# Pixels on one DMA queue and convolution weights on another, in a windowed-attention kernel on eight cores

## The chip, the cores and the metric

The kernel runs on all 8 cores of one Trainium2 chip, and every core works on its own eighth of the output. A core has five engines with instruction streams of their own: TensorE (PE, with its weight loads shown as PEld), VectorE (DVE), ScalarE (ACT), GpSimd (POOL) and SyncE (SP). Transfers between the chip's main memory and the core's own memory are done by 16 DMA engines; an instruction on SP or ACT only hands a transfer to them ("issue"). The metric is the device time in microseconds of the slowest core.

## The reference

A convolution of 8x8 pixels with stride 8 makes one vector per patch, from which keys and values come; each pixel's query attends to the 3x3 patches around its own, for 8 heads of 16 channels. Everything is in float32.

```python
pf = lax.conv_general_dilated(x, Wp, (8, 8), 'VALID', ...)      # x: (2, 128, 128, 128), Wp: (128, 128, 8, 8)
pf = gelu(batch_norm(pf + bp))                                  # (2, 128, 16, 16)
q  = conv1x1(x, Wq, bq)                                         # a query for every pixel
kv = conv1x1(pf, Wkv, bkv)                                      # a key and a value for every patch
ku, vu = unfold3(k), unfold3(v)                                 # the 3x3 patches around each patch
attn = softmax(einsum('bpqd,bpdk->bpqk', q, ku) * scale)
out  = einsum('bpqk,bpdk->bpqd', attn, vu)
return conv1x1(out, Wo, bo)
```

## The kernel before, in words

Each core owns a quadrant of one image, 8x8 patches, and loads one more row and column of patches for the windows: 9x9 = 81 patches, `CELLS`. The pixels lie in `x_sb[channel, kh, kw, patch]` and the convolution weights in `wp_sb[in channel, kh, kw, out channel]`, where (kh, kw) is the place of a pixel in its patch. Both are stored in main memory in the blocks in which they are loaded: `X_PARTS` says that the pixels come as one transfer for each kh (two halves for kh 0), 9 transfers in all, and `WP_PARTS` that the weights come as two for each kh (3 and 5 columns kw for kh 0, and 4, 2 and 2 for kh 7), 17 in all. Each transfer writes one contiguous row into each of 128 partitions. A row of pixels has 2592 bytes (1296 in kh 0), a row of weights 2048 (1536 and 2560 in kh 0, 1024 in the last two). Beside these there are `early_sb` (vectors, masks and the query matrix, 588 bytes a row) and `mats_sb` (four 128x128 matrices, 2048 bytes a row). Every transfer has a semaphore of its own.

In MB (millions of bytes), a pixel transfer of one kh is 0.332 (a half of kh 0 is 0.166), a weight transfer is 0.262 (0.197 and 0.328 in kh 0, 0.131 for the last two), `early` is 0.075 and `mats` 0.262. The sum of all is 7.19.

TensorE's order is written out by hand. It begins with 29 matmuls on constants. Then, for each kh, comes `queries(kh - 2)` (line 234, from kh 2 on; two matmuls, four rows of the profile) and the convolution's matmuls `taps(kh, n)` (line 252; 16 matmuls, 32 rows of the profile for one kh), which wait for the weights' part n and the pixels. So the order on TensorE from kh 5 on is queries 3, taps 5, queries 4, taps 6, queries 5, taps 7. After taps 7 come half of the last queries (line 244), the key and value matmuls (lines 271 and 273), and then the attention in 16-pixel-row steps, which load nothing more.

ScalarE issues two transfers, computes a square root and warms the Gelu table for the batch norm, then copies each kh's queries out (line 382), applies the Gelu (line 400) and shares the attention's work. SyncE issues all other loads, each without waiting, and later the stores (line 209).

Of the kernel before, what the change touches and what calls it, by code (L numbers as in the profile page):

```python
# [13 lines left out]
B, C, H, W = 2, 128, 128, 128  # L14
WS = 8
# [8 lines left out]
CELLS = CONV * CONV  # L24
# [40 lines left out]
def build(nc, x, wp, early, mats, out):  # L65
# [5 lines left out]
    with ExitStack() as ctx:  # L71
        def sb(name, shape):
            return ctx.enter_context(nc.sbuf_tensor(name, shape, F32))

        def sem(name):
            return ctx.enter_context(nc.semaphore(name))


        x_sb = sb("x_sb", [C, WS, WS, CELLS])
        wp_sb = sb("wp_sb", [C, WS, WS, C])  # L80
        mats_sb = sb("mats_sb", [C, 4, C])
        early_sb = sb("early_sb", [C, EARLY])
# [40 lines left out]
        x_parts, wp_parts = X_PARTS, WP_PARTS  # L123

        def block_of(flat, parts, kh, n, width):

            a, b = parts[kh][n]
            first = (kh * WS + a) * C * width
            return flat[first:first + (b - a) * C * width].rearrange("(c n) -> c n", c=C)

        x_landed = [[sem(f"x_landed{kh}_{n}") for n in range(len(x_parts[kh]))] for kh in range(WS)]
        wp_landed = [[sem(f"wp_landed{kh}_{n}") for n in range(len(wp_parts[kh]))]
                     for kh in range(WS)]
        early_landed = sem("early_landed")
# [32 lines left out]
        def vec(n):  # L167
            return vecs_sb[:, n:n + 1]
# [9 lines left out]
        def out_step_kept(s):  # L178

            return (out_kept[0], s + 1) if s < ACT_OUTS else (out_kept[1], s - ACT_OUTS + 1)  # L180

        def group_kept(s, ab):

            return out_kept[ab], ACT_OUTS + s - WHOLE_OUTS + 1 if ab == 0 else s - ACT_OUTS + 1
# [3 lines left out]
        @block.sync  # L188
        def _(sp):


            for kh in range(WS):
                for n, (a, b) in enumerate(x_parts[kh]):
                    sp.dma_start(x_sb[:, kh, a:b, :].rearrange("c w n -> c (w n)"),  # L194
                                 block_of(x, x_parts, kh, n, CELLS)).then_inc(x_landed[kh][n], 16)
                for n, (a, b) in enumerate(wp_parts[kh]):
                    if (kh, n) != (0, 0):
                        sp.dma_start(wp_sb[:, kh, a:b, :].rearrange("c w n -> c (w n)"),  # L198
                                     block_of(wp, wp_parts, kh, n, C)).then_inc(wp_landed[kh][n], 16)
            sp.dma_start(mats_sb[:, :, :], mats).then_inc(late_landed, 16)  # L200

            cols = PAIRS * TAPS
            for s in range(STEPS - 1):
                if s < WHOLE_OUTS:
                    sp.wait_ge(*out_step_kept(s))
                else:
                    for ab in range(2):
                        sp.wait_ge(*group_kept(s, ab))
                sp.dma_start(out[:, s], out_sb[:, s, :]).then_inc(out_stored, 16)
            last = STEPS - 1  # L210
            for ab in range(2):
                sp.wait_ge(*group_kept(last, ab))
                sp.dma_start(out[:, last, ab * cols:(ab + 1) * cols],
                             out_sb[:, last, ab * cols:(ab + 1) * cols]).then_inc(out_stored, 16)
            sp.wait_ge(out_stored, 16 * (STEPS + 1))
# [150 lines left out]

        @block.scalar
        def _(act):
            first, end = wp_parts[0][0]
            act.dma_start(wp_sb[:, 0, first:end, :].rearrange("c w n -> c (w n)"),  # L370
                          block_of(wp, wp_parts, 0, 0, C)).then_inc(wp_landed[0][0], 16)
            act.dma_start(early_sb[:, :], early).then_inc(early_landed, 16)
            act.wait_ge(var_eps_ready, 1)
            nc.scalar.activation(bn[:, 1:2], bn[:, 0:1], ACT.Sqrt).then_inc(std_ready, 1)

            act.wait_ge(bn_ready, 1)
            nc.scalar.activation(bn[:, 8:9], bn[:, 6:7], ACT.Gelu)

            def keep_queries(kh):

                act.wait_ge(q_done, kh + 1)
                nc.scalar.activation(  # L382
                    q_sb[:, :, :, kh * WS:(kh + 1) * WS].rearrange("p i j w -> p (i j) w"),
                    q_ps[kh % 2][:, :].rearrange("p (w n) -> p n w", w=WS),
                    ACT.Identity, bias=vec(BQ)).then_inc(q_kept, 1)

            def keep_last_queries(half):
                act.wait_ge(q_done, Q_ROWS + 1 + half)
                rows = slice(half * OWN // 2, (half + 1) * OWN // 2)
                nc.scalar.activation(  # L390
                    q_sb[:, rows, :, Q_ROWS * WS:].rearrange("p i j w -> p (i j) w"),
                    q_ps[half][:, :].rearrange("p (w n) -> p n w", w=TAPS - Q_ROWS * WS),
                    ACT.Identity, bias=vec(BQ)).then_inc(q_kept, 1)

            for kh in range(Q_ROWS):
                keep_queries(kh)


            act.wait_ge(conv_done, 1)
            nc.scalar.activation(pf_sb[:, :], conv_ps[:, 0:CELLS], ACT.Gelu,  # L400
                                 bias=bn[:, 7:8], scale=bn[:, 6:7]).then_inc(pf_ready, 1)
            keep_last_queries(0)

            act.wait_ge(kv_done, 2)
            act.wait_ge(grids_zeroed, 2)
            v_grid = v_sb[:, 0:GRID * GRID].rearrange("p (i j) -> p i j", i=GRID)
            nc.scalar.activation(v_grid[:, 1:1 + CONV, 1:1 + CONV],  # L407
                                 v_ps[:, 0:CELLS].rearrange("p (i j) -> p i j", i=CONV),
                                 ACT.Identity, bias=vec(BV)).then_inc(v_ready, 1)

            nc.scalar.activation(bn[:, 9:10], bn[:, 6:7], ACT.Exp)
            keep_last_queries(1)

            def exponentials(s):
                act.wait_ge(shifted_ready, s + 1)
                nc.scalar.activation(exps[:, s, :], shifted[:, s, :], ACT.Exp).then_inc(exps_ready, 1)  # L416

            def keep_output_values(n):
                act.wait_ge(u_done, n + 1)
                nc.scalar.activation(u_sb[:, 2 * n:2 * n + 2, :, :].rearrange("p s g c -> p (s g c)"),  # L420
                                     u_ps[n % 2][:, :], ACT.Copy).then_inc(u_kept, 1)

            def keep_attn_t(s):
                act.wait_ge(attn_t_done, s + 1)
                nc.scalar.activation(attn_t[:, s, :, :, :].rearrange("p m g t -> p (m g t)"),  # L425
                                     attn_t_ps[s % 2][:, :], ACT.Copy).then_inc(attn_t_kept, 1)

            def keep_out(s):
                act.wait_ge(out_done, s + 1)
                nc.scalar.activation(out_sb[:, s, :], out_ps[s % 2][:, :], ACT.Identity, bias=vec(BO))\  # L430
                    .then_inc(out_kept[0], 1)

            def keep_group_out(s):
                act.wait_ge(group_out_done[0], s - WHOLE_OUTS + 1)
                nc.scalar.activation(out_sb[:, s, 0:PAIRS * TAPS], group_out_ps[s - WHOLE_OUTS][0],
                                     ACT.Identity, bias=vec(BO)).then_inc(out_kept[0], 1)

            exponentials(0)
            keep_output_values(0)
            exponentials(1)  # L440
            keep_output_values(1)
            exponentials(2)
            keep_output_values(2)
            keep_output_values(3)
            for s in range(STEPS):
                keep_attn_t(s)
                if s + 3 < STEPS:
                    exponentials(s + 3)
                if 1 <= s <= ACT_OUTS:
                    keep_out(s - 1)  # L450
                if s - 1 >= WHOLE_OUTS:
                    keep_group_out(s - 1)
            keep_group_out(STEPS - 1)
# [190 lines left out]
```

## Time and profile before

| | us |
|---|---|
| median of 3 runs | 59.48 (58.33 to 61.19) |
| profiled execution, its own time | 58.53 |
| its span on the slowest core (core 5) | 56.4 |
| spans of the 8 cores | 54.7 to 56.4 |
| PE busy on core 5 | 46.3 (82%) |
| ACT busy | 23.6 (42%) |
| POOL busy | 17.0 (30%) |
| DVE busy | 16.9 (30%) |

The span runs from the first instruction to the last; 2.1 us of the profiled execution's time lie around it. The loads move 7.19 MB on each core, nearly all in the first 27 to 28 us, and the stores 2.10 MB from about 43 us on. The page's queue q1 is SyncE's and q10 is ScalarE's.

### The profile page before, as it was taken

To read this page: it belongs to the slowest core of one execution; us is meant where nothing else is said; L and a number is where in the kernel's file an instruction comes from. 1 tells how busy PE (TensorE), PEld (TensorE's weight loads), DVE (VectorE), ACT (ScalarE), POOL (GpSimd) and SP (SyncE) were. 2 spreads that over 40 slices of the span, in tenths; PEclk is the share of its full clock that TensorE was granted. 3 is DMA by queue.
4 is the path that set the end of the run, shared out by engine and by line. 5 is a ranking of instruction groups with operands and counts; after the bars stand their busy time and mean duration, and the time that the engine had idled before them with its cause. 6 is when DMAs were issued, how large, how long until landed. Compare 5 with 4: busy or idle time off the path is not lost.

```text
span 56.4 us, 1534 instructions; the slowest of 8 cores (54.7 to 56.4 us)
## 1 busy us (share of the span) xinstructions
PE 46.3 (82%) x641; PEld 34.4 (61%) x641; DVE 16.9 (30%) x51; ACT 23.6 (42%) x43; POOL 17.0 (30%) x55
## 2 busy tenths in 40 slices
PE   4984029899999579869669999999999999999900
PEld 4963027882854456254454569778888788868500
DVE  0000270000000000000000964789459393773330
ACT  0800371000431404040406985545473949957600
POOL 6996000000000000000000698357707816590000
PEclk9999965555999999999999999999999999999999
DMA  0597999899999999997100000000000043556573
GB/s 0 99 273 178 230 263 296 304 303 297 306 312 332 328 328 344 276 317 282 36 17 0 0 12 0 0 12 0 0 0 12 0 186 126 190 190 232 189 253 126
DMA packets 5334, 9.38 MB, mean 166 GB/s; under 512 B 592, under 2 KB 1616, under 8 KB 5328
## 3 DMA queue, kind: packets, MB, share of 16 engines
q1 hardware_dynamic: 5040, 9.01, 51.1%
q10 hardware_dynamic: 288, 0.27, 1.9%
q8 instruction: 5, 0.08, 0.6%
q14 instruction: 1, 0.01, 0.1%
HBM read 7.19 MB, written 2.10 MB: 165 GB/s over the span
## 4 chain that ended last, share of the span: by engine, by line
PE 41%; SPq 24%; DMA 24%; issue 2%; POOL 2%; DVE 1%; ACT 1%; POOLq 0%
DMA wp_sb<-wp_in 24%; SPq L198 15%; PE bank L345 13%; PE bank L290 9%; SPq L194 9%; PE bank L309 7%; PE bank L323 7%; POOL v_heads L564 2%; PE bank L244 2%; PE bank L252 1%; DVE out_sb L546 1%; PE bank L271 1%; ACT v_sb L407 1%; PE bank L273 0%; POOLq L558 0%
## 5 line engine op out<-in xcount | busy, mean ns | idle before, releaser
L252 PEld LDWEIGHTS bank<-x_sb,wp_sb 128*64 128x64 f32 x256 | 11.9, 155 | 12.8 <-issue 6.7
L252 PE MATMUL bank<-x_sb,wp_sb 128*64 128x81 f32 x256 | 13.7, 259 | 6.4 <-DMA wp_sb<-wp_in 6.2
L564 POOL TENSOR_TENSOR v_heads<-v_sb,early_sb 128x32 f32<-128x32 f32 x16 | 3.6, 257 | 26.5 <-ACT v_sb L407 26.5
L580 POOL TENSOR_TENSOR attn<-exps,recips 128x72 f32<-128x72 f32 x32 | 8.9, 308 | 6.9 <-DVE recips L527 6.9
L382 ACT ACTIVATE q_sb<-bank,early_sb 128x512 f32<-128x512 f32 x6 | 4.1, 688 | 14.9 <-PE bank L234 14.9
L345 PE MATMUL bank<-attn_t,u_sb 128*128 128x256 f32 x32 | 8.4, 389 | 0.0
L487 DVE SCALAR_TENSOR_TENSOR k_heads<-bank,early_sb 128x72 f32<-128x72 f32 x3 | 0.7, 287 | 22.6 <-PE bank L271 22.6
L234 PE MATMUL bank<-x_sb,early_sb 128*64 128x512 f32 x24 | 7.0, 667 | 0.0
L290 PE MATMUL bank<-k_heads,q_sb 128*64 128x72 f32 x128 | 6.5, 245 | 0.0
L290 PEld LDWEIGHTS bank<-k_heads,q_sb 128*64 128x64 f32 x128 | 5.4, 138 | 1.9 <-issue 1.3
L345 PEld LDWEIGHTS bank<-attn_t,u_sb 128*128 128x128 f32 x32 | 5.4, 190 | 0.8 <-ACT attn_t L425 0.2
L425 ACT ACTIVATE attn_t<-bank 128x512 f32<-128x512 f32 x8 | 4.8, 600 | 2.0 <-PE bank L323 2.0
L323 PE MATMUL bank<-mats_sb,attn 128*128 128x128 f32 x32 | 5.0, 278 | 0.0
L522 DVE TENSOR_REDUCE sums<-exps 128x32 f32<-128x288 f32 x8 | 3.6, 449 | 3.3 <-ACT exps L416 3.3
L416 ACT ACTIVATE exps<-shifted 128x288 f32<-128x288 f32 x8 | 3.5, 443 | 2.3 <-DVE shifted L517 2.3
L309 PE MATMUL bank<-mats_sb,v_heads 32*32 32x128 f32 x128 | 4.3, 271 | 0.1
L323 PEld LDWEIGHTS bank<-mats_sb,attn 128*128 128x128 f32 x32 | 3.7, 140 | 1.1 <-POOL attn L580 0.4
L511 DVE TENSOR_REDUCE maxes<-bank 128x32 f32<-128x288 f32 x8 | 3.5, 435 | 2.2 <-PE bank L290 2.2
L222 PE MATMUL bank<-const-bfloat16-1.0 128*32 128x128 bf16 x29 | 3.2, 309 | 0.8 <-PEq L628 0.8
L517 DVE TENSOR_TENSOR shifted<-bank,maxes 128x288 f32<-128x288 f32 x8 | 3.6, 449 | 0.0
L309 PEld LDWEIGHTS bank<-mats_sb,v_heads 32*32 32x32 f32 x128 | 3.2, 104 | 0.6 <-POOL v_heads L564 0.3
L553 POOL MEMSET attn<- 128x4096 f32 x1 | 3.5, 3515 | 0.0
(41 smaller groups left out, 30.3 us busy)
## 6 DMA issues: line engine op xcount, KB each, us to landing
wp_sb<-wp_in SPq DMA_DIRECT2D x13, 256.0 KB, 9.7
x_sb<-x_in SPq DMA_DIRECT2D x7, 324.0 KB, 9.8
out<-out_sb SPq DMA_DIRECT2D x7, 256.0 KB, 2.1
x_sb<-x_in SPq DMA_DIRECT2D x2, 162.0 KB, 4.2
wp_sb<-wp_in SPq DMA_DIRECT2D x1, 320.0 KB, 6.4
wp_sb<-wp_in SPq DMA_DIRECT2D x2, 128.0 KB, 13.2
mats_sb<-mats_in SPq DMA_DIRECT2D x1, 256.0 KB, 12.9
out<-out_sb SPq DMA_DIRECT2D x2, 128.0 KB, 2.0
```

The source lines that it names most:

```text
L194: sp.dma_start(x_sb[:, kh, a:b, :].rearrange("c w n -> c (w n)"), block_of(x, x_parts, kh, n, CELLS)).then_inc(x_landed[kh][n], 16)
L198: sp.dma_start(wp_sb[:, kh, a:b, :].rearrange("c w n -> c (w n)"), block_of(wp, wp_parts, kh, n, C)).then_inc(wp_landed[kh][n], 16)
L234: mm = nc.tensor.matmul(q_ps[kh % 2][cols, :], wq_sb[:, cols], own_pixels(kh)[:, :, 0:OWN, 0:OWN], start=True, stop=True)
L252: mm = nc.tensor.matmul(conv_ps[cols, 0:CELLS], wp_sb[:, kh, kw, cols], x_sb[:, kh, kw, :], start=(kh + kw == 0), stop=(kh + kw == 2 * (WS ...
L290: mm = nc.tensor.matmul(score_ps[s % SCORE_BANKS][ab * TAPS:(ab + 1) * TAPS, p * SCORES:(p + 1) * SCORES], q_sb[:, r, c, :], k_heads[:, :, ...
L309: mm = nc.tensor.matmul(u_ps[n % 2][rows, col:col + C], v_heads[rows, s, ab, :, :, :].rearrange("p h r c -> p (h r c)"), mats_sb[rows, WO, ...
L323: tr = nc.tensor.transpose(attn_t_ps[s % 2][:, p * PIX:(p + 1) * PIX], attn[:, s, p, :, :, :].rearrange("p h r c -> p (h r c)"), mats_sb[: ...
L345: mm = nc.tensor.matmul(into, u_sb[:, s, ab, :], attn_t[:, s, :, ab, :], start=True, stop=True, skip_group_check=True)
L382: nc.scalar.activation(q_sb[:, :, :, kh * WS:(kh + 1) * WS].rearrange("p i j w -> p (i j) w"), q_ps[kh % 2][:, :].rearrange("p (w n) -> p ...
L425: nc.scalar.activation(attn_t[:, s, :, :, :].rearrange("p m g t -> p (m g t)"), attn_t_ps[s % 2][:, :], ACT.Copy).then_inc(attn_t_kept, 1)
L564: mul = nc.gpsimd.tensor_tensor(v_heads[:, s, ab, :, :, :], v_grid[:, r:r + 4, c:c + 4].unsqueeze(1).broadcast_to([C, HEADS_EACH, 4, 4]), ...
L580: mul = nc.gpsimd.tensor_tensor(attn[:, s, p, :, r:r + 3, c:c + 3], e.rearrange("p (h r c) -> p h r c", h=NH, r=3), over_window, ALU.mult)
```

## The change: who issues which load

SyncE now issues the 17 weight transfers and `mats`, and ScalarE issues the 9 pixel transfers, with `early` second among them. The sizes, the blocks, the semaphores and every wait stay as they are, and so does all the work on the engines.

```diff
         @block.sync
             for kh in range(WS):
-                for n, (a, b) in enumerate(x_parts[kh]):
-                    sp.dma_start(x_sb[:, kh, a:b, :].rearrange("c w n -> c (w n)"),
-                                 block_of(x, x_parts, kh, n, CELLS)).then_inc(x_landed[kh][n], 16)
                 for n, (a, b) in enumerate(wp_parts[kh]):
-                    if (kh, n) != (0, 0):
-                        sp.dma_start(wp_sb[:, kh, a:b, :].rearrange("c w n -> c (w n)"),
-                                     block_of(wp, wp_parts, kh, n, C)).then_inc(wp_landed[kh][n], 16)
+                    sp.dma_start(wp_sb[:, kh, a:b, :].rearrange("c w n -> c (w n)"),
+                                 block_of(wp, wp_parts, kh, n, C)).then_inc(wp_landed[kh][n], 16)
...
         @block.scalar
-            first, end = wp_parts[0][0]
-            act.dma_start(wp_sb[:, 0, first:end, :].rearrange("c w n -> c (w n)"),
-                          block_of(wp, wp_parts, 0, 0, C)).then_inc(wp_landed[0][0], 16)
-            act.dma_start(early_sb[:, :], early).then_inc(early_landed, 16)
+            for kh in range(WS):
+                for n, (a, b) in enumerate(x_parts[kh]):
+                    act.dma_start(x_sb[:, kh, a:b, :].rearrange("c w n -> c (w n)"),
+                                  block_of(x, x_parts, kh, n, CELLS)).then_inc(x_landed[kh][n], 16)
+                    if (kh, n) == (0, 0):
+                        act.dma_start(early_sb[:, :], early).then_inc(early_landed, 16)
             act.wait_ge(var_eps_ready, 1)
```

SyncE's first rows before the change, each a transfer in its order of issue, with the elements of 128 partition rows:

```order
1 L194 DMA x_sb<-x_in 128x324 x2
2 L198 DMA wp_sb<-wp_in 128x640
3 L194 DMA x_sb<-x_in 128x648
4 L198 DMA wp_sb<-wp_in 128x512 x2
5 L194 DMA x_sb<-x_in 128x648
6 L198 DMA wp_sb<-wp_in 128x512 x2
```

SyncE's rows with the change, from the first transfer to `mats`:

```order
1 L194 DMA wp_sb<-wp_in 128x384
2 L194 DMA wp_sb<-wp_in 128x640
3 L194 DMA wp_sb<-wp_in 128x512 x13
4 L194 DMA wp_sb<-wp_in 128x256 x2
5 L196 DMA mats_sb<-mats_in 128x512
```

The pixels no longer stand between the weights: 18 transfers are left of 26, and the tenth of them is the second half of kh 4's weights.

ScalarE's first rows before the change, up to the copying out of the queries:

```order
1 L370 DMA wp_sb<-wp_in 128x384
2 L372 DMA early_sb<-early_in 128x147
3 L374 ACT_TABLE_LOAD
4 L374 ACTIVATE bn<-bn 128x1
5 L377 ACT_TABLE_LOAD
6 L377 ACTIVATE bn<-bn 128x1
7 L382 ACTIVATE q_sb<-bank,early_sb 128x64x8 x6
```

The same stretch of ScalarE with the change:

```order
1 L367 DMA x_sb<-x_in 128x324
2 L370 DMA early_sb<-early_in 128x147
3 L367 DMA x_sb<-x_in 128x324
4 L367 DMA x_sb<-x_in 128x648 x7
5 L372 ACT_TABLE_LOAD
6 L372 ACTIVATE bn<-bn 128x1
7 L375 ACT_TABLE_LOAD
8 L375 ACTIVATE bn<-bn 128x1
9 L380 ACTIVATE q_sb<-bank,early_sb 128x64x8 x6
```

Ten transfers now stand ahead of the table load and the square root, where two stood. TensorE, VectorE and GpSimd have the same instructions in the same order.

## Rows read from the trace of the kernel before

**Rows 1.** The cores' spans: core 5, the slowest, and core 7.

```profile
core 5: 56.4 us, clock 0.939
...
core 7: 54.9 us, clock 0.996
```

**Rows 2.** The chain that ended last, core 5 (start us, us, what).

```profile
15.24 13.43 DMA wp_sb<-wp_in
...
28.72 0.83 PE bank L252 x16
29.56 0.88 PE bank L244 x4
```

**Rows 3.** Waits of core 5 (us in total, times, longest us).

```profile
PE bank L252 <- DMA wp_sb<-wp_in: 6.2, 7, 3.0
```

**Rows 4.** TensorE on core 7 in order of time (start us, us, what; idle before).

```profile
8.22 1.62 PE L252 MATMUL bank<-x_sb,wp_sb 128*64 128x81 f32 x20 [2.99 <-DMA wp_sb<-wp_in]
...
22.28 1.39 PE L252 MATMUL bank<-x_sb,wp_sb 128*64 128x81 f32 x32 [0.71 <-DMA wp_sb<-wp_in]
...
24.41 1.36 PE L252 MATMUL bank<-x_sb,wp_sb 128*64 128x81 f32 x32
25.61 1.03 PE L234 MATMUL bank<-x_sb,early_sb 128*64 128x512 f32 x4
26.55 1.35 PE L252 MATMUL bank<-x_sb,wp_sb 128*64 128x81 f32 x32
27.70 1.07 PE L244 MATMUL bank<-x_sb,early_sb 128*64 128x512 f32 x4
```

**Rows 5.** DMA queues of core 5, from 3 to 4 us, then 4 to 5.

```profile
q1 hardware_dynamic: 142, 0.16, 70.0%
q10 hardware_dynamic: 139, 0.15, 52.5%
...
q1 hardware_dynamic: 84, 0.13, 52.1%
q10 hardware_dynamic: 81, 0.04, 18.6%
```

**Rows 6.** SyncE's issues on core 7, in order of time (start us, us).

```profile
11.38 1.31 SPq L198 DMA_DIRECT2D wp_sb<-wp_in  x2
12.74 0.75 SPq L194 DMA_DIRECT2D x_sb<-x_in  x1
...
15.23 2.17 SPq L198 DMA_DIRECT2D wp_sb<-wp_in  x3
```

**Rows 7.** DMA issues of core 7 under way at 12.1, 12.8, 16.8 us (KB, us to landing).

```profile
wp_sb<-wp_in SPq DMA_DIRECT2D x1, 256.0 KB, 10.8
...
x_sb<-x_in SPq DMA_DIRECT2D x1, 324.0 KB, 10.9
...
wp_sb<-wp_in SPq DMA_DIRECT2D x1, 128.0 KB, 10.4
```

**Rows 8.** Stretches of core 0, then core 1 (engines' busy us, PEclk, DMA share, GB/s).

```profile
3.00:4.00 1.00, 1.00 (x10) 0.76 (x8) 0.00 (x0) 0.00 (x0) 1.00 (x1) 1.00 1.11 378
8.00:26.00 18.00, 16.22 (x236) 10.99 (x236) 0.13 (x1) 3.64 (x6) 0.00 (x0) 1.00 0.98 311
...
3.00:4.00 1.00, 1.00 (x10) 0.76 (x8) 0.00 (x0) 0.00 (x0) 1.00 (x1) 1.00 1.01 327
8.00:26.00 18.00, 16.11 (x236) 10.86 (x236) 0.00 (x0) 3.67 (x7) 0.00 (x0) 1.00 0.98 307
```

**Rows 9.** Two stretches of core 5, the same columns.

```profile
4.00:4.50 0.50, 0.05 (x3) 0.06 (x3) 0.00 (x0) 0.00 (x0) 0.50 (x1) 1.00 0.59 98
...
8.00:12.00 4.00, 3.48 (x44) 3.09 (x46) 0.32 (x2) 0.27 (x2) 0.00 (x0) 0.50 0.97 293
```

**Rows 10.** ScalarE on core 5 in order of time (start us, us).

```profile
1.17 0.45 ACTq L372 DMA_DIRECT2D early_sb<-early_in  x1
...
14.49 0.69 ACT L382 ACTIVATE q_sb<-bank,early_sb 128x512 f32<-128x512 f32 x1 [5.87 <-PE bank L234]
```

## The prediction, made before the changed kernel ran

> **What bounds the kernel now.** I read the cores' spans first: the slowest is core 5 with 56.4 us, and core 7 has 54.9 [rows 1]. Then the chain of waits: on core 5 it stands for 13.43 us on a weight transfer, issued at 15.24 us and landed at 28.7, and goes on over the last taps (28.72) and the last queries (29.56) [rows 2]. Then the wait list: TensorE's taps waited 6.2 us for weights in 7 waits [rows 3]. So core 5 is bound by loading up to 29 us, and by work after it. The row to read next is TensorE's order of time on core 7 [rows 4]: from 22.28 us to 27.70 there is no more wait. One kh costs there 2.14 us (24.41 to 26.55): 1.20 of taps and 0.94 of queries. Core 7 is bound by TensorE over its last three kh already, and the loads are only just ahead of it. The end of the convolution (start of line 244) is at 27.70 on core 7 and, by a chain that reaches 29.56 with a pipelined overlap of about 0.2, near 29.4 on core 5. From there to the span's end it is 27.2 us on core 7 (54.9 - 27.70) and 27.1 on core 5; nothing there depends on loads, and the change leaves it alone.
>
> So two things can move the end: when the bytes come, and in which order they come. The order matters because TensorE has little slack in which to catch up.
>
> **What is moved: issuing.** An issue costs about 0.45 us at the start [rows 10] and 0.65 to 0.75 later [rows 6]. SyncE loses 9 and gains one, so it is done about 5 us sooner; ScalarE goes from 2 to 10, 10 x 0.45 to 0.75 = 4.5 to 7.5 us, so its queue is free at 5.3 to 8.3 us instead of 1.7. Behind them are queued on ScalarE a table load, the square root, a second table load and the warming Gelu, with VectorE's batch-norm steps waiting for the root. ScalarE's first real work is at 14.49 us, after a wait of 5.87 us for TensorE [rows 10]. Half a dozen us of cover against a delay of 2 us or so: cost nothing. If that cover were gone, it would push the copying of queries 0, which TensorE needs back only at queries 2, so still nothing. What the earlier issuing of weights gains on SyncE is also nothing by itself: kh 5's pixels and weights on core 7 were issued between 10.7 and 12.7 us and land 10.8 us later [rows 6, 7]. With landing that far behind issuing, the issue is not what is late.
>
> **What is moved: the order of arrival.** This is the term that counts. In one queue the bytes come in the order issued. With two queues, the rows show how they share: from 3 to 4 us, with both queues loaded, SyncE's moved 142 packets and ScalarE's 139, and from 4 to 5 us 84 and 81, though ScalarE's then carried small rows, 0.04 MB against 0.13 [rows 5]. A packet is one partition row here, so the queues share row for row, not byte for byte. Now count rows. The second half of kh 4's weights is the 10th transfer on SyncE: 1280 rows, 0.197 + 0.328 + 8 x 0.262 = 2.62 MB. In the same time ScalarE's queue also moves 1280 rows, which is all it has: 9 pixel transfers and `early`, 2.65 + 0.075 = 2.73 MB. So that half lands when 5.35 MB have come. Before, it landed after 0.93 (kh 0 with `early`) + 4 x 0.856 = 4.35 MB. The pixels of kh 5, 6 and 7 have been put ahead of it. From there on only weights are left, and the last weight lands after 6.92 MB, as before. The delay in MB is 0 at kh 1, 0.33 at kh 2, 0.66 at kh 3, 1.00 at kh 4, and falls to 0 at kh 7.
>
> The landings of before turn MB into time. On core 7 the last half of kh 5's weights (5.21 MB) was the second of two issues from 11.38 us on, so issued at about 12.03, and landed 10.8 us later, at 22.8; the pixels of kh 6 (5.54 MB), issued at 12.74, landed 10.9 later, at 23.65 [rows 6, 7]. 5.35 MB is 0.14 of the 0.33 between them: 23.2 us. From that moment TensorE still owes half of taps 4 (0.6) and three times queries and taps (3 x 2.14 = 6.4): 23.2 + 7.0 = 30.2 us. The last weights, the third of three issues from 15.23 us, landed 10.4 us after about 16.65, at 27.05 [rows 6, 7], and are no longer what it waits for. So the convolution on core 7 ends at 30.2 instead of 27.7: +2.5 us, span 57.4. On core 5 the same interpolation (its kh 5 weights landed at 22.2 and kh 6 pixels at 22.9) gives 22.5 us, end at 29.5 against 29.4, since its own last weight lands at 29.0: +0.1, span 56.5. The same working gives the other six cores 56.1 to 56.9. **The slowest core goes from 56.4 to 57.4: +1.0 us.** The work that hid nothing before (waiting at kh 2 to 4) only grows, the waits at kh 6 and 7 go away, and what is late next is TensorE itself.
>
> The same count at the start: taps of kh 0's second part need the second pixel half, now the third transfer on its queue: 1.19 MB instead of 0.93, about 0.8 to 1 us after 8.2 us [rows 4]. kh 1's weights need 1.79 MB either way, so this delay is lost in the next wait. It costs nothing.
>
> **The unknown: the rate of two queues.** In 3 to 4 us, with both queues loaded, cores 0 and 1 moved 378 and 327 GB/s, sum 705; over 8 to 26 us, with one queue, 311 and 307, sum 618 [rows 8]. That is 14% more. Against it: it is one microsecond at the start of loading, other cores are lower in it, and the share of busy DMA engines is 0.98 over the long stretch, so one queue doesn't leave them idle. On the other hand, from 4.0 to 4.5 us core 5's DMA engines were busy only 0.59, at 98 GB/s [rows 9], though eight transfers had been issued; a second loaded queue may fill such holes. Bounds: a loss of 3% of rate (two streams disturbing each other, 0.5 us) to a gain of 14%. I take 0, since the long stretch with busy engines is nearest to what will run.
>
> The Trainium skill, page "DMA: Bandwidth & Descriptors", section "Issuing engines are not separate DMA queues", says that transfers started from several engines run on the same 16 DMA engines, and that doing so saves only the sequencer's time of issuing. By that rule the gain in rate is 0 and the sum is the +1.0 above; by the one microsecond of trace that speaks against it, the sum would be the -1.1 below.
>
> **Rivals.** (1) *The rate rises* while both queues are loaded. At 14% core 7's 18 us from 5 to 23.2 become 15.9, so kh 4 is in at 21.1, the convolution ends at 28.1 and the span is 55.3; core 5's last weight also lands 2 us sooner. Slowest core 55.3, -1.1 us. At half the gain it is +0. For it: rows 8 and 9's hole. Against: busy share 0.98. (2) *TensorE's clock falls at the wrong time.* On core 5 the granted clock was 0.50 (the 1.2 GHz level) from 8 to 12 us [rows 9], after TensorE had stood idle for 3.0 us [rows 3]; core 7 with an idle time of 2.99 kept its clock [rows 4]. With pixels ahead of weights the first idle time grows to 3.9 us. A fall there costs nothing as long as it is over by 20 us, since kh 2 to 4 are waited for anyway. But the middle now has a kh every 4 us with 2.14 us of work. If a fall reaches over the last 7.0 us of owed work, half of it or more is done at half speed: +3.5, span 60.9, +4.5 us. It decides only if the fall comes after 20 us; the waits there are 1 to 2 us each, and before no wait that short was followed by a fall. (3) *The row-for-row sharing doesn't hold* for long transfers, and the queues advance in proportion to what each has left, or ScalarE's issues come slowly enough to keep pixels in step. Then the order of arrival is nearly that of before, and the time too: 0, within 0.3.
>
> **How the numbers follow.** Forecast (order of arrival, rate unchanged) 0.50; rate rises 0.25; clock 0.10; no real change in order 0.15. The sum is made against the profiled execution: 58.53 + 1.0 = 59.5. The median of the three runs is 0.95 above that execution, which would give 60.5; the runs spread over 2.9 us, so I take the middle, 60.0. Range: the low end is rival 1 from the profiled execution, 58.53 - 1.1 = 57.4, nearly all of it, 57.6; the high end is the median with +1.8 (core 7's landings a little later than read, or a loss of rate) and a part of the clock case, 62.0. Two per cent, about what a measurement of this kernel can tell from no change, is 1.2 us, so the forecast of +1.0 lies inside it. Slower by more: a third of the forecast (0.17), the clock (0.10), and 0.05 of the rest, 0.32. Faster by more: not quite half of rival 1 and a little of rival 3, 0.15. Within: 0.53.
>
> **What would show it.** In the changed kernel's trace: equal packet counts on both queues up to about 22 us, and then q1 alone; the last pixels landing at about 22 to 23 us instead of 26; waits for weights at kh 2 to 4 longer, of 1 to 2 us each; from kh 5 to the end of the convolution no wait at all, with line 244 starting at 28.8 to 30.2 us on every core; the last weights landing at 27 to 29 us as before; ScalarE's square root at 7 to 9 us. GB/s over 8 to 22 us above 330 would be rival 1; a PEclk of 0.5 after 20 us would be rival 2; pixels landing late, in step with the weights, rival 3. The prediction is wrong if loading gets quicker than I allow, since all of the loss is in waiting for kh 4.

## Result: the kernel became slower, by a ratio of 1.017

The changed kernel takes 59.51 us (median of 5 runs, 58.95 to 60.09). The median of five runs of the kernel before, the three above and two more, is 59.14. In some executions of each of these kernels a few cores take some per cent longer; every ratio here leaves those out, which makes it **1.0173, with a 95% interval of 1.0092 to 1.0253**, where the medians of all runs are 1.006 apart, and where the profile itself is of one (both queues in step, the same with `mats` last, and all pixels but kh 7's from ScalarE), waits and starts are read from it and not spans. That is about +1.0 us: slower, clear of noise, and still inside 2%. The profiled execution of the changed kernel took 58.95 us, its slowest core 56.9.

The first view is again that of the cores. Here are their spans with the change:

```profile
core 0: 56.6 us, clock 1.000
core 1: 56.6 us, clock 0.940
core 2: 56.6 us, clock 0.940
core 3: 56.6 us, clock 0.930
core 4: 56.9 us, clock 0.928
core 5: 56.8 us, clock 0.940
core 6: 56.3 us, clock 1.000
core 7: 56.1 us, clock 1.000
```

Before, the spans ran from 54.7 to 56.4 us; now they run from 56.1 to 56.9. The quick ones lost most: core 7 went from 54.9 [rows 1] to 56.1, core 5 only from 56.4 to 56.8. That is what is to be expected if one thing has come to bind all cores, and it binds later than what bound the quick ones. The last queries (line 244 before, 240 now) say it without the stores behind them: they began at 27.66 to 29.39 us before and begin at 28.85 to 29.65 now, so the median core is 1.0 us later and the latest only 0.26.

TensorE in order of time on core 7 shows it (start us, us, what, idle before). These rows answer to [rows 4]; line 248 is the taps, line 230 the queries, line 240 the last queries:

```profile
8.97 1.62 PE L248 MATMUL bank<-x_sb,wp_sb 128*64 128x81 f32 x20 [3.53 <-DMA x_sb<-x_in]
...
20.91 0.79 PE L248 MATMUL bank<-x_sb,wp_sb 128*64 128x81 f32 x16 [0.40 <-DMA wp_sb<-wp_in]
22.42 0.79 PE L248 MATMUL bank<-x_sb,wp_sb 128*64 128x81 f32 x16 [0.72 <-DMA wp_sb<-wp_in]
23.04 1.04 PE L230 MATMUL bank<-x_sb,early_sb 128*64 128x512 f32 x4
23.91 1.33 PE L248 MATMUL bank<-x_sb,wp_sb 128*64 128x81 f32 x32
25.04 1.07 PE L230 MATMUL bank<-x_sb,early_sb 128*64 128x512 f32 x4
...
27.91 1.33 PE L248 MATMUL bank<-x_sb,wp_sb 128*64 128x81 f32 x32
29.04 1.08 PE L240 MATMUL bank<-x_sb,early_sb 128*64 128x512 f32 x4
```

The row at 22.42 us is the second half of kh 4's taps, and its wait is the last one. From there TensorE runs 6.62 us without a gap, to line 240 at 29.04 us, where it stood at 27.70 before. On the other cores it is 6.6 to 6.7 us, on core 5 alone 7.2. The chain of waits says the same on core 4, the slowest (start us, us, what):

```profile
5.84 16.64 DMA wp_sb<-wp_in
...
22.52 0.79 PE bank L248 x16
23.31 0.87 PE bank L230 x4
24.18 1.13 PE bank L248 x32
```

Before, the chain stood on a transfer that landed at 28.7 us [rows 2], the last but one of the weights. Now it leaves the loads 6 us sooner, with kh 4. On all eight cores the second half of kh 4 began at 22.2 to 22.7 us, and line 240 between 28.85 and 29.65.

The queues of core 7 (packets, MB, share of 16 engines), from 10 to 12 us, 20 to 22, and 22 to 24:

```profile
q10 hardware_dynamic: 144, 0.33, 54.3%
q1 hardware_dynamic: 144, 0.27, 46.0%
...
q1 hardware_dynamic: 243, 0.44, 64.8%
q10 hardware_dynamic: 100, 0.22, 32.0%
...
q1 hardware_dynamic: 360, 0.65, 103.4%
q10 hardware_dynamic: 8, 0.01, 2.0%
```

A whole transfer is 144 packets in these counts, 128 rows and 16 small ones (SyncE's 18 transfers are 2592 packets, ScalarE's ten 1440). So 144 against 144 is row for row, for long transfers as for the short ones of [rows 5]; over 8 to 20 us it is 895 against 891. ScalarE's queue, with the longer rows, takes 0.33 MB of each 0.60 and is used up at about 22 us. Rate is not what changed. Core 7 over 8 to 20 us (engines' busy us, PEclk, DMA share, GB/s), before and with the change:

```profile
8.00:20.00 12.00, 10.28 (x146) 7.49 (x148) 0.00 (x0) 2.06 (x3) 0.00 (x0) 1.00 1.02 309
...
8.00:20.00 12.00, 9.85 (x128) 7.23 (x128) 1.34 (x9) 3.55 (x6) 0.00 (x0) 1.00 0.98 309
```

It is 309 GB/s both times, and over all eight cores the sum went from 2474 to 2490 GB/s, +0.6%. By 22 us core 7 had moved 5.81 MB before and 5.71 with the change, so the start of loading gave no lead either.

### The profile page after: what moved, and what is told of

Read it like the earlier page. It is cut to its first block, busy times and chain, and to the rows that moved or that the text cites. A ratio compares the mean times of both kernels' runs of the same rounds, so it can differ in the third digit from the quotient of the medians.

```text
span 56.9 us, 1534 instructions; the slowest of 8 cores (56.1 to 56.9 us)
## 1 busy us (share of the span) xinstructions
PE 45.1 (79%) x641; PEld 34.5 (61%) x641; DVE 16.9 (30%) x51; ACT 23.6 (42%) x43; POOL 17.0 (30%) x55
## 3 DMA queue, kind: packets, MB, share of 16 engines
q10 hardware_dynamic: 1440, 2.73, 15.6%
## 4 chain that ended last, share of the span: by engine, by line
PE 51%; DMA 29%; SPq 8%; POOL 2%; issue 1%; DVE 1%; ACT 1%; POOLq 0%
DMA wp_sb<-wp_in 29%; PE bank L341 13%; PE bank L286 9%; SPq L194 8%; PE bank L248 7%; PE bank L305 7%; PE bank L319 7%; PE bank L230 5%; POOL v_heads L562 2%; PE bank L240 2%; DVE out_sb L544 1%; PE bank L267 1%; ACT v_sb L405 1%; PE bank L269 0%; POOLq L556 0%
## 5 line engine op out<-in xcount | busy, mean ns | idle before, releaser
L248 PE MATMUL bank<-x_sb,wp_sb 128*64 128x81 f32 x256 | 13.1, 259 | 7.3 <-DMA x_sb<-x_in 4.8
```

Of the source, the lines that this page charges most:

```text
L248: mm = nc.tensor.matmul(conv_ps[cols, 0:CELLS], wp_sb[:, kh, kw, cols], x_sb[:, kh, kw, :], start=(kh + kw == 0), stop=(kh + kw == 2 * (WS ...
```

## Experiments

Each ratio is to the kernel before, run beside it on the same chip, with a 95% interval.

**Twice the same kernel.** The changed kernel again, later:

> The changed kernel once more, beside the other kernels of this call. Theory and rival alike: ratio 1.010 to 1.025. It is here so that the others are compared with it on one chip.

Measured: 1.0176 (1.0110 to 1.0241). The loss is real and repeats.

**Queries ahead.** If the loss is work owed after kh 4, it goes when less is owed. The pixels are now early, so the queries can be, too. On the changed kernel:

```diff
-                if kh >= Q_LAG:
-                    queries(kh - Q_LAG)
                 for n in range(len(wp_parts[kh])):
                     if n < len(x_parts[kh]):
                         pe.wait_ge(x_landed[kh][n], 16)
+                    for q in QUERIES_AT.get((kh, n), []):
+                        for landed in x_landed[q]:
+                            pe.wait_ge(landed, 16)
+                        queries(q)
                     last = taps(kh, n)
+QUERIES_AT = {(1, 0): [0], (2, 0): [1], (3, 0): [2], (4, 0): [3, 4], (4, 1): [5]}
```

> Changed kernel, with TensorE's query matmuls moved ahead: queries 0, 1, 2 before taps 1, 2, 3, queries 3 and 4 before taps 4, queries 5 before the second half of taps 4. Nothing else is moved. Theory (order of arrival: pixels take bandwidth from weights, and TensorE owes too much work when kh 4's weights land): the work owed after 22.5 us falls from 6.6 us to about 4.0, so the weights' landing at 27 to 29 us becomes the end again; line 240's first row on the slowest core at 28.5 to 29.3, on core 7 below 28, spans 54.7 to 56.4; 0.5 to 1.0 us quicker than the changed kernel, level with the kernel before (ratio 0.985 to 1.00). Rival (the loss comes from two queues disturbing each other, or from ScalarE's issuing): the query order doesn't matter, ratio 1.017 as for the changed kernel.

Measured: **0.9894 (0.9805 to 0.9983)**. Against the changed kernel that is some 3% (0.9894 / 1.0173 = 0.973, from runs at different times), more than the 0.5 to 1.0 us expected; side by side on one chip, further below, it is 2%. Line 240 stood at 28.15 to 28.73 us on the eight cores, and their spans were 56.0 to 56.6. Core 7 was not below 28 as expected, but at 28.67. It is bound by loading again there. TensorE on core 7:

```profile
23.48 2.74 PE L248 MATMUL bank<-x_sb,wp_sb 128*64 128x81 f32 x64
26.77 2.10 PE L248 MATMUL bank<-x_sb,wp_sb 128*64 128x81 f32 x48 [0.56 <-DMA wp_sb<-wp_in]
28.67 1.07 PE L240 MATMUL bank<-x_sb,early_sb 128*64 128x512 f32 x4
```

Its last wait is for the second half of kh 6, at 26.77 us; no queries stand between the taps any more.

**The same idea in the old order**, as a control. In the kernel before, each query one kh sooner; the pixels there come only kh by kh:

```diff
-                if kh >= Q_LAG:
-                    queries(kh - Q_LAG)
+QUERIES_AT = {(kh, 0): [kh - 1] for kh in range(1, Q_ROWS + 1)}
```

(with the loop of the kernel above)

> Kernel before, with queries kh-1 in place of kh-2 ahead of taps kh (queries 5 ahead of taps 6, none ahead of taps 7). A control: is the query order worth anything by itself in the old order of arrival? Theory: on the slowest core the last weights decide, so ratio 0.99 to 1.00, with cores like 6 and 7 a few tenths of a us sooner. Rival (the kernel before is bound by TensorE on all cores over the last kh): 0.9 us quicker, ratio 0.985.

Measured: 1.0015 (0.9966 to 1.0063). So queries sooner are worth nothing in the old order of arrival. The trace gives the reason: on all eight cores TensorE waited for weights of kh 7 just ahead of the last queries. Core 1, TensorE:

```profile
27.57 1.35 PE L252 MATMUL bank<-x_sb,wp_sb 128*64 128x81 f32 x32 [1.63 <-DMA wp_sb<-wp_in]
28.73 1.07 PE L244 MATMUL bank<-x_sb,early_sb 128*64 128x512 f32 x4
```

The rival in which TensorE bound every core before is out. The edit does one thing more than its name says: the queries now stand behind the wait for the next pixels, which shows on four cores as waits of 0.2 to 0.65 us at kh 5 or 6. As the last weights end the stage anyway, this leaves the reading as it is.

**Both queues, but in step.** Two queues without the new order of arrival:

```diff
+SP_LOADS = [("w", 0, 0), ("x", 0, 1)]
+ACT_LOADS = [("x", 0, 0), "early", ("w", 0, 1)]
+for kh in range(1, WS):
+    first, second = (SP_LOADS, ACT_LOADS) if kh % 2 else (ACT_LOADS, SP_LOADS)
+    first.append(("x", kh, 0))
+    second.append(("w", kh, 0))
+    first.append(("w", kh, 1))
+    if kh == WS - 1:
+        second.append(("w", kh, 2))
```

> Loads divided evenly over both queues, but so that pixels and weights of each kh arrive together as before: for odd kh SyncE takes the pixels and the second half of the weights and ScalarE the first half, for even kh the other way round. Theory (only the order of arrival matters, the rate is the same): ratio 1.00, with up to 0.5 us more because the last piece of weights now shares with the matrices; GB/s over 8 to 20 us 306 to 320 per core. Rival (two loaded queues disturb each other, or ScalarE's ten or more issues cost something): ratio 1.017 or more. Rival (two queues are faster): GB/s over 330 and ratio below 0.985.

Measured: 1.0093 (1.0036 to 1.0151), above what was expected. The profile suggests a cause. Core 4, TensorE (line 262 is the taps):

```profile
28.17 1.02 PE L262 MATMUL bank<-x_sb,wp_sb 128*64 128x81 f32 x24
30.18 0.50 PE L262 MATMUL bank<-x_sb,wp_sb 128*64 128x81 f32 x8 [0.99 <-DMA wp_sb<-wp_in]
```

It waits there for the last piece, two columns of weights, which now shares the engines row for row with `mats` on the other queue. Rows of `mats` have 2048 bytes and rows of that piece 1024. So `mats` was put behind it on the same queue:

```diff
-            sp.dma_start(mats_sb[:, :, :], mats).then_inc(late_landed, 16)
+ACT_LOADS.append("mats")
```

> As the kernel with both queues in step, but with the four matrices behind the last weights on the same queue, so that the last weights share with nothing. Theory: the 0.9% of that kernel came from the matrices beside the last weights (TensorE waited until 30.2 us for them on core 4); now the last weights land at 27 to 29 us, ratio 0.995 to 1.005. Rival (two queues, or issuing from ScalarE, cost something whatever the order): ratio stays at 1.009 or more.

Measured: 1.0065 (1.0030 to 1.0099). No core waits for that last piece any more, and the last queries begin at 27.98 to 29.22 us; but the intervals of the two kernels overlap, so it is not shown that the move gained time. The rate on core 7 is 314 GB/s over 8 to 20 us. Most of the 1.7% is gone with two full queues (the changed kernel beside it: 1.0176), so the order of arrival is the greater part. The rest of 0.65% is 0.15% above the range expected and clear of 1. It is not explained. The first wait is long there too (kh 0's second part at 8.4 to 10.3 us), but the experiment on that wait, below, finds that it costs nothing measurable.

**One queue, the new order.** The counterpart, and the sharpest test: no second queue, but the bytes in the changed kernel's order, written out on SyncE.

```diff
+SP_LOADS = [("x", 0, 0), ("w", 0, 1), ("x", 0, 1)]
+PIXELS = list(range(1, WS))
+for kh in range(1, WS):
+    for n in range(len(WP_PARTS[kh])):
+        SP_LOADS.append(("w", kh, n))
+        if PIXELS:
+            SP_LOADS.append(("x", PIXELS.pop(0), 0))
+ACT_LOADS = [("w", 0, 0), "early"]
```

> The kernel before, with its one loaded queue, but with the order in which the changed kernel's bytes arrive written out by hand on SyncE: one pixel transfer after each half of weights, so that all pixels are issued ahead of the second half of kh 4's weights, 5.35 MB as in the changed kernel. Theory (the order is the whole loss): ratio 1.013 to 1.022, kh 4's second half at 22 to 23 us, line of the last queries at 28.8 to 29.6 on all cores, no wait between. Rival (the second queue or ScalarE's issuing is the loss): ratio 1.00.

Measured: **1.0299 (1.0200 to 1.0397)**, above the range expected. The order alone, with one queue, brings at least the whole loss, and seven cores show it as in the changed kernel: kh 4's second half at 22.4 to 23.1 us, the last queries at 29.06 to 29.75, no wait between, spans of 56.6 to 57.3. Core 4, TensorE (line 261 is the taps, line 243 the queries):

```profile
22.44 0.79 PE L261 MATMUL bank<-x_sb,wp_sb 128*64 128x81 f32 x16 [0.84 <-DMA wp_sb<-wp_in]
23.06 1.04 PE L243 MATMUL bank<-x_sb,early_sb 128*64 128x512 f32 x4
```

Core 7 spans 59.2, for another reason. Its TensorE, and then the stretches around it (PEclk is the third number from the end):

```profile
23.67 1.35 PE L261 MATMUL bank<-x_sb,wp_sb 128*64 128x81 f32 x16 [1.86 <-DMA wp_sb<-wp_in]
24.80 1.92 PE L243 MATMUL bank<-x_sb,early_sb 128*64 128x512 f32 x4
26.51 1.51 PE L261 MATMUL bank<-x_sb,wp_sb 128*64 128x81 f32 x32
```

```profile
22.00:23.60 1.60, 0.00 (x0) 0.00 (x0) 0.00 (x0) 0.00 (x0) 0.00 (x0) 0.97 0.96 309
23.60:26.50 2.90, 2.83 (x20) 1.61 (x22) 0.00 (x0) 0.00 (x0) 0.00 (x0) 0.50 0.97 299
26.50:28.00 1.50, 1.50 (x36) 1.48 (x34) 0.00 (x0) 0.69 (x1) 0.00 (x0) 0.86 0.38 136
```

TensorE had stood idle for 1.86 us, its granted clock fell to 0.50 (the 1.2 GHz level), and half of taps 4 with queries 3, 1.5 us elsewhere (22.42 to 23.91 in the changed kernel), took 2.84 (23.67 to 26.51). That is the clock rival of the prediction, in the place it named. It did not occur in either profile of the changed kernel: PEclk was 1.00 over 20 to 26 us on all cores. Nor does it belong to this order alone: in a run of the kernel before beside it, 61.56 us long, a single core had a span of 59.4 us at a mean granted clock of 0.971, where core 7 here has 59.2 at 0.971; no profile says when its clock fell. Whether such falls account for the ratio's excess over 1.017 in the unprofiled runs, which spread from 60.66 to 62.83 us, is open.

The same one-queue order, with the queries ahead (the diff of the first experiment on top):

> The same one-queue order with pixels ahead, and with the query matmuls ahead as in the kernels with queries ahead. Theory: the loss goes as it did with two queues, ratio 0.985 to 1.00. Rival (the gain of the kernels with queries ahead comes from two queues): 1.01 or more.

Measured: 0.9954 (0.9902 to 1.0006). The cure works with one queue as with two: 3.4% between this kernel and the one above it, of which the part above some 2% may be the clock.

**Parts of the dose.** ScalarE issues the pixels of kh 0 to 3 alone, the rest stays among SyncE's weights:

```diff
+SP_LOADS = []
+for kh in range(WS):
+    if kh >= 4:
+        SP_LOADS.append(("x", kh, 0))
+    SP_LOADS += [("w", kh, n) for n in range(len(WP_PARTS[kh]))]
+ACT_LOADS = [("x", 0, 0), "early", ("x", 0, 1), ("x", 1, 0), ("x", 2, 0), ("x", 3, 0)]
```

> Half the dose: ScalarE issues pixels of kh 0 to 3 only, SyncE issues the pixels of kh 4 to 7 in their old places among the weights. ScalarE's rows are then used up when kh 2's weights are in, and from kh 3 on everything arrives as before. Theory: waits at kh 2 shift, kh 4's second half of weights lands at 19.5 to 21 us instead of 22.5, ratio 1.00. Rival (issuing pixels from ScalarE costs by itself): about half or more of the 1.7%.

Measured: 0.9993 (0.9932 to 1.0054). By the count of rows the bytes arrive from kh 3 on as in the kernel before, and the time is that of the kernel before: issuing six transfers from ScalarE costs by itself nothing that these runs can tell from zero.

Then all but the pixels of kh 7:

```diff
-    if kh >= 4:
+    if kh >= 7:
-ACT_LOADS = [("x", 0, 0), "early", ("x", 0, 1), ("x", 1, 0), ("x", 2, 0), ("x", 3, 0)]
+ACT_LOADS = [("x", 0, 0), "early", ("x", 0, 1)] + [("x", kh, 0) for kh in range(1, 7)]
```

> Nearly the whole dose: ScalarE issues the pixels of kh 0 to 6, SyncE those of kh 7 in their old place. The second half of kh 4's weights is then behind 5.02 MB in place of 5.35 (before: 4.35). Theory: it lands about 1 us sooner, at 21.3 to 22.3 us, and TensorE's 6.6 us of owed work end at 28.0 to 29.0; the slowest core is decided half by that and half by the last weights: ratio 1.003 to 1.012, between the half dose (0.999) and the whole (1.018). Rival (cost in proportion to transfers issued by ScalarE): 1.016.

Measured: 1.0001 (0.9943 to 1.0058), below the range expected. The direction fits (less than the whole dose), but not the size: one more pixel transfer ahead of kh 4 makes the difference between nothing and 1.7%. TensorE on core 4 (line 259 is the taps):

```profile
22.23 0.79 PE L259 MATMUL bank<-x_sb,wp_sb 128*64 128x81 f32 x16 [0.47 <-DMA wp_sb<-wp_in]
...
29.87 0.50 PE L259 MATMUL bank<-x_sb,wp_sb 128*64 128x81 f32 x8 [1.02 <-DMA wp_sb<-wp_in]
```

It gets kh 4 at 22.2 us, hardly sooner than in the changed kernel, and still catches up with the last weights and waits for them, as they land late, at 29.9. Cores 0 and 2 do the same. On the other five TensorE is not held up by the last weights and begins the last queries at 28.28 to 28.99 us; in the changed kernel it was 28.85 to 29.65, and on the slowest core of the kernel before 29.39. Owed work costs only what exceeds the time left to the last weights on the slowest core, and that fits a loss which sets in late instead of growing with each transfer. It is one profile; that the step from nothing to 1.7% comes in this way is argued and not shown.

**The long first wait.** ScalarE issues the second pixel half ahead of `early`:

```diff
-                    if (kh, n) == (0, 0):
+                    if (kh, n) == (0, 1):
                         act.dma_start(early_sb[:, :], early).then_inc(early_landed, 16)
```

> Changed kernel, with the second pixel half of kh 0 issued ahead of the vectors and the query matrix on ScalarE. It becomes the second transfer on its queue and is due after about 0.86 MB in place of 1.19, so taps of kh 0's second part start 0.5 to 1 us sooner (at about 8.2 in place of 9.0 us). Theory: that wait is not on the path, since kh 4's weights decide at 22.5 us; ratio the same as the changed kernel's, within 0.3%. Rival (the longer first idle time costs time, by TensorE's clock or otherwise): 0.5 to 1% quicker than the changed kernel.

Measured: 1.0159 (1.0089 to 1.0229), beside 1.0176 for the changed kernel on the same chip. On core 7 the second part of kh 0 began at 7.87 us instead of 8.97, on all cores at 7.2 to 7.9, and nothing was gained: kh 1's pixels were then waited for, and its taps began on core 7 at 11.57 us, where they began at 11.53. The same with the queries ahead:

> The changed kernel with queries ahead, and with the second pixel half of kh 0 issued ahead of the vectors. Theory: ratio to the kernel before 0.985 to 0.995, as the queries alone gave 0.989; the early start adds nothing, or up to 0.3% since less work is pushed into the middle. Rival (the early idle time costs): 0.980 or less.

Measured: 0.9953 (0.9913 to 0.9993), 57.80 us against 58.18 for the kernel before beside it, with all cores at 55.0 to 55.6 us. Against the kernel just above, on the same chip and different in the queries alone, it is 0.9953 / 1.0159 = 0.980. With the first kernel with queries ahead (0.9894) this is the second version that beats both the kernel before and the changed one; their intervals overlap, so which of the two is better stays open.

## Why the prediction was right, and where not

- **The main term.** "The slowest core goes from 56.4 to 57.4: +1.0 us" came out as a ratio of 1.017, 1.0 us, in the timed runs, and as +0.5 (56.9) in the profiled one. That the number fits is in part luck. The prediction had it from one core: core 7 was to go from 54.9 to 57.4 and become the slowest, while the others stayed within 56.1 to 56.9. Core 7 came out at 56.1 as the quickest. What grew instead is the middle of the field, by 1.0 us at the last queries (28.1 to 29.1). The forecast of 60.0 us was 0.5 above the median of 59.51: its baseline was 59.0, the middle between the profiled execution (58.53) and the median of three runs.
- **The sharing, row for row**, held within a few packets (895 against 891), though a packet is not always a row: 16 of a transfer's 144 are small ones. Kh 4's second half was waited for until 22.2 to 22.7 us, near the 22.5 counted for core 5 and 0.8 sooner than the 23.2 counted for core 7. As a count of bytes the working is loose: core 7 had moved 5.86 MB by 22.4 us, not 5.35, so a transfer counts as landed some time after its share has been moved on average. The forecast used landings of before, which hold such a lag too. The two one-queue kernels show that the order of arrival, not the second queue, is what counts.
- **The owed work was mis-sized.** It was put at 7.0 us (0.6 + 3 x 2.14) and measured 6.62 on core 7. The cycle of taps and queries in a backlog is 2.00 us (23.04 to 25.04), where [rows 4] gave 2.14 with a small gap in each. With the landing 0.8 us sooner than read on core 7 (22.4 against 23.2), that core grew by 1.2 us, not 2.5. Cores 4 and 6 grew by 1.7 and 1.6 us, to 56.9 and 56.3, inside the 56.1 to 56.9 counted for the six others, and the slowest is now core 4. On core 4 only 1.1 of the 1.7 us lies ahead of the last queries (28.02 to 29.14); 0.6 lies behind the last VectorE work (53.84 to 56.9 us, before 52.76 to 55.2), where only stores are left and the prediction had no change.
- **No gain in rate** was taken, and there is none: 309 GB/s both times on core 7. The microsecond at 3 to 4 us with 705 GB/s on two cores [rows 8] was a property of that moment, not of two queues. By the Trainium skill, page "DMA: Bandwidth & Descriptors", section "Issuing engines are not separate DMA queues", several issuers save only issuing time; the trace agrees on the rate, with 309 GB/s before and after.
- **The waits in the middle** were put at 1 to 2 us each at kh 2 to 4. At kh 2 no core waited; core 7 waited 0.24 us at kh 3 and 0.40 + 0.72 at kh 4, and the sum at kh 4 was 0.8 to 1.6 us over the cores. The signs named for kh 5 to 7 (no wait, line 240 at 28.8 to 30.2 us) came as named.
- **Issuing costs nothing**: right in the sum, wrong in a detail. ScalarE was done at 7.2 us and its square root ran at 8.50, as counted. But "SyncE is done about 5 us sooner" did not happen. On core 7:

```profile
0.74 13.25 SPq L194 DMA_DIRECT2D wp_sb<-wp_in  x17
14.04 4.16 SPq L196 DMA_DIRECT2D mats_sb<-mats_in  x1
```

It ended at 18.20 us, before at 18.4. The late issues are long, as if held back by what is still under way (last section). As nothing stands behind `mats` until the stores, that cost nothing.
- **The first wait** grew as counted in its end (8.22 to 8.97 us on core 7) and less in its length (2.99 us [rows 4] to 3.53, for the pixels instead of the weights, where 3.9 was named). That it doesn't matter is shown by the experiment with the second pixels first. The granted clock fell early on five cores, before on three; there is no experiment on that, but in the changed kernel's profile the cores with and without such a fall begin kh 4's second half at 22.46 to 22.73 and 22.21 to 22.50 us.
- **The clock rival** was put low by the words "before no wait that short was followed by a fall", for waits of 1 to 2 us. The trace of the kernel before already spoke against them. On core 2 TensorE waited 1.88 us, and its granted clock from 8 to 12 us was 0.50 (TensorE's row, then the stretch):

```profile
7.78 1.62 PE L252 MATMUL bank<-x_sb,wp_sb 128*64 128x81 f32 x20 [1.88 <-DMA wp_sb<-wp_in]
...
8.00:12.00 4.00, 3.49 (x52) 3.27 (x52) 0.32 (x2) 0.28 (x2) 0.00 (x0) 0.50 1.00 305
```

Core 6 waited 1.93 us there and kept its clock. With one queue the same happened after 20 us, behind 1.86 us of waiting. It was rare: of the 104 cores in the thirteen profiles of this case, one shows a fall between 20 and 31 us.

## What to carry to other kernels

In this kernel two loaded queues shared the DMA engines row for row (895 packets against 891 in 12 us): the stream with fewer and longer rows, 1280 rows of pixels and vectors against 2304 of weights and matrices, ran ahead of the other and took bandwidth from it. Before splitting streams that are consumed together, count at how many bytes each consumer's last operand lands, and add the work still owed from there; the later of that and the last landing is the end. If operands do come early, move the work that needs only them into the waits, which here turned a loss of 1.7% into a gain of 0.5 to 1% (with one queue 0.5%, within the noise).

## What the runs showed of the hardware that was not expected

SyncE's last issue took far longer than the first: 0.38 to 0.43 us each at the start, 4.16 us for the last one, with 17 transfers ahead of it. On core 7 its queue had moved 928 packets when that issue began and 1263 when it ended, at 144 a transfer 6.4 and 8.8 of them, so 9 to 11 transfers were unfinished. In the kernel before it was 10, when its 26th and last load had been issued at 18.4 us. It looks as if a queue took no more than about that many; this is a reading of two traces, not tested. And a granted clock of 0.50 followed an idle time of TensorE of 1.86 us in mid-kernel, and one of 1.88 us early in the kernel before, while waits of 1.46 us in the changed kernel's second profile and of 2.99 us before [rows 4] were followed by none.
